# The first batch of each stage normalised and transposed inside the last body of the preceding stage

### Which function is being tuned?

```python
# layer 0: gated memory
mp = memory @ W_mem.T
ctx = softmax(x @ mp.T / sqrt(512)) @ mp
x = rmsnorm(x + sigmoid([x, ctx] @ W_gate.T + b_gate) * ctx) * norm_w
# layers 1 and 2: gated cross attention (16 heads of 64) and feed-forward (2048 wide)
q = layernorm(x, ln_q) @ Wq / 8;  k, v = split(media @ Wkv)
x = x + tanh(attn_gate) * (softmax(mask(q @ k.T)) @ v) @ Wo
x = x + tanh(ff_gate) * gelu(layernorm(x, ln_ff) @ W1) @ W2
# layer 3: two experts "l" and "v", chosen token by token by vm
h = rmsnorm(x, ln_in)
q, k, v = split(where(vm, h @ v_qkv, h @ l_qkv));  q, k = rotary(q, k)
x = x + where(vm, ctx @ v_dense, ctx @ l_dense)      # ctx = causal attention of q, k, v
x = x + cross_attention(rmsnorm(x, ln_post_cross), encoder_outputs) @ cdense
m = rmsnorm(x, ln_post_attn)
x = x + where(vm, mlp_v(m), mlp_l(m))                # silu(m @ gate) * (m @ up) @ down
```

### What was edited?

At six borders (G to A1, A1 to F1, F1 to A2, A2 to F2, F2 to Q3, C3 to Ml) the next stage's batch 0 is normalised, transposed and split by the last body of the stage before, so the separate `TR`, `norm` and split at the head of each stage go. At the border to Q3 only `xn` moves; `xnv` with its transposes stays. In G the norm that ends layer 0 for batch 3 moves into A1's first body. In A1 and A2 the norm of a later batch runs between the splits of the queries. GpSimd instead of VectorE zeroes `kbd` and `vbd`, after its splits of that stage's weights. The reciprocal square root takes three Newton steps instead of four. VectorE's bodies in A are unrolled, and TensorE's bodies in F are one loop. The diff is cut to its core.

```diff
@@ GpSimd
-            split(0, ahead)
+            done = 0
+            for l in "12":
+                if "A" + l in phases:
+                    upto = index_of["wo" + l, 7] + 1
+                    split(done, upto)
+                    done = upto
+                    if l == "1":
+                        pool.wait_ge(kst_stored, 32 * 3)
+                        zero(kbd, k_zeroed)
+                        pool.wait_ge(g_added, B * T)
+                        zero(vbd, v_zeroed)
+                    else:
+                        pool.wait_ge(y_done, y0["F1"] + FF * B)
+                        zero(kbd, k_zeroed)
+                        zero(vbd, v_zeroed)
+            split(done, ahead)
@@ TensorE, phase_G
-                pe.wait_ge(g_gated, B * T)
+                pe.wait_ge(xn_ready, xn0["G"] + 1)
+                for k in range(KT):
+                    pe.wait_ge(g_gated, (B - 1) * T + k + 1)
+                    for t in range(T):
+                        last = nc.tensor.transpose(ring[:, (g0 + 2 + k) % 4, t * P:(t + 1) * P],
+                                                   xn[:, t, k * P:(k + 1) * P], ident[:])
+                    last.then_inc(g_xT_full, 1)
@@ TensorE, phase_A
                     TO(0, n, m, at["TO0"], at["S0"] + 4)
-                    if not last:
-                        TR(ph, n + at["TR"], m + at["TR"], xn0[ph] + b + 2)
+                    TR(ph, n + at["TR"], m + at["TR"], xn0[ph] + b + 1)
...
-                TR(ph, start, start, xn0[ph] + 1)
-                Q(0, start, start, 4)
+                if l == "1":
+                    pe.wait_ge(g_xT_lo, B * KT)
+                Q(0, start, start, 0)
@@ TensorE, phase_F
-                    if not last:
-                        TR(ph, n + FF, m + FF, xn0[ph] + b + 2)
+                    TR(ph, n + FF, m + FF, xn0[ph] + b + 1)
                     down(FF - 1, n)
-                TR(ph, start, start, xn0[ph] + 1)
-                with pe.Fori(0, B - 1) as b:
-                    body(b, start + 4 + b * 20, start + 4, False)
-                body(B - 1, start + 4 + (B - 1) * 20, start + 4, True)
+                with pe.Fori(0, B) as b:
+                    body(b, start + b * 20, start)
@@ TensorE, phase_Q3
-                TR("Q3", start, start, xn0["Q3"] + 1)
-                TR("Q3", start + 4, start + 4, None, xnv)
+                TR("Q3", start, start, xn0["Q3"] + 1, xnv)
@@ TensorE, phase_C3 (phase_M loses its TR ahead of the loop)
-                    if not last:
-                        pe.wait_ge(scores_copied, copied0["C3"] + b * 8 + 8)
-                        pe.wait_ge(xn_ready, xn0["C3"] + b + 2)
-                        for k in range(KT):
-                            transposes(n + k0, m + k0, xn, k)
-                        k0 += 4
+                    pe.wait_ge(scores_copied, copied0["C3"] + b * 8 + 8)
+                    pe.wait_ge(xn_ready, xn0["C3"] + b + 2)
+                    for k in range(KT):
+                        transposes(n + k0, m + k0, xn, k)
+                    k0 += 4
@@ VectorE, rsqrt
-                for _ in range(4):
+                for _ in range(3):
@@ VectorE, phase_G (tail is now memory_norm)
-                        tail(b - 1)
+                        memory_norm(b - 1)
...
+                    else:
+                        dve.wait_ge(x_done, xd0["G"] + T)
+                        norm(0)
                     for t in range(T):
                         dve.wait_ge(g_gate, b * T + t + 1)
...
-                tail(B - 1)
+                for k in range(KT):
+                    dve.wait_ge(g_xT_hi, (B - 1) * KT + k + 1)
+                    step(nc.vector.tensor_copy(xT[0][:, k, :], xn[:, k, :]))
+                    settle()
+                    nc.vector.tensor_tensor(xT[1][:, k, :], xn[:, k, :], xT[0][:, k, :].bitcast(F32),
+                                            ALU.subtract).then_inc(g_xT_lo, 1)
@@ VectorE, phase_A
+                def Q_and_norm(n, m, b):
+                    moments(lambda t: tile_of(b, t))
+                    q_lo(n, m, 0)
+                    inverse(1e-5, False)
+                    q_lo(n, m, 1)
+                    normalise(b)
+                    q_lo(n, m, 2)
+                    q_lo(n, m, 3)
...
-                    if not last:
-                        split_T(n + at["TR"])
+                    split_T(n + at["TR"])
                     body.scores = copied0[ph] + b * 8 + 4
                     S(b, n + at["S1"], m + at["S1"])
+                    if l == "1" and b == 0:
+                        memory_norm(B - 1)
+                    if b == B - 2:
+                        dve.wait_ge(x_done, xd0[ph] + T)
                     if not last:
-                        Q(n + at["Q2"], m + at["Q2"])
+                        Q_and_norm(n + at["Q2"], m + at["Q2"], (b + 2) % B)
                     TO(n + at["TO1"], m + at["TO1"])
-                    if prefetch:
-                        norm(b + 2)
                     residual(b, gate, y0[ph] + b * 8 + 8)
 
                 dve.wait_ge(x_done, xd0[ph])
-                norm(0)
-                for part in kbd + vbd:
-                    nc.vector.memset(part[:].bitcast(F32), 0.0).then_inc(kv_zeroed, 1)
-                split_T(start)
-                Q(start + 4, start + 4)
-                norm(1)
...
+                Q_and_norm(start, start, 1)
+                for b in range(B):
+                    body(b)
@@ VectorE, phase_F (last body; the others are as before)
+                for j in range(FF):
+                    hidden(b, n, j)
+                    if j == FF // 2:
+                        if l == "1":
+                            norm(0)
+                        else:
+                            norm_rms(0, "l")
+                if l == "1":
+                    split_T(n + FF)
+                else:
+                    norm_lo(xT, n + FF, start + FF, PARAMS.index("L3_xattn_ln_in_w"))
+                residual(b, gate, y0[ph] + b * FF + FF)
@@ VectorE, phase_Q3
-                norm_rms(0, "lv")
-                norm_lo(xT, start, start, g)
-                norm_lo(xTv, start + 4, start + 4, g)
+                for t in range(T):
+                    ins = nc.vector.tensor_scalar(xnv[:, t, :], tile_of(0, t), wrs[:, 1, t:t + 1], None, ALU.mult)
...
+                norm_lo(xTv, start, start, g)
@@ VectorE, phase_C3 (phase_M loses its norm and split ahead of the loop)
                     if prefetch:
                         norm_rms(b + 2)
+                    elif not last:
+                        dve.wait_ge(x_done, xd0["C3"] + T)
+                        norm_rms(0, "l")
```

More of the change, by code:

```diff
@@ L236, in a_layout @@
             at, n = {}, 0
-            for name, k in (("S0", 4), ("Q1", 4), ("TO0", 8)) + (() if last else (("TR", 4),)) \
-                    + (("S1", 4),) + (() if last else (("Q2", 4),)) + (("TO1", 8),):
+            for name, k in (("S0", 4), ("Q1", 4), ("TO0", 8), ("TR", 4), ("S1", 4)) \
+                    + (() if last else (("Q2", 4),)) + (("TO1", 8),):
                 at[name] = n
@@ L381, in load_kv @@
                 sp.wait_ge(vst_stored, 32 * 2)
-                sp.wait_ge(kv_zeroed, 4 * (li + 1))
+                sp.wait_ge(k_zeroed, 2 * (li + 1))
                 for b in range(B):
-                    n = start + 8 + (b - 1) * 36
+                    n = start + 4 + (b - 1) * 36
                     if b:
@@ L415, in _ @@
             else:
-                sp.wait_ge(x_done, 1 + sum(B * T for ph in phases if ph not in ("K0", "Q3")))
+                sp.wait_ge(x_done, xd0[phases[-1]] + B * T)
             for b in range(B):
@@ L440, in split, with zero @@
                                             ALU.subtract).then_inc(w_ready, 1)
-            split(0, ahead)
+            def zero(parts, s):
+                for part in parts:
+                    nc.gpsimd.memset(part[:].bitcast(F32), 0.0).then_inc(s, 1)
+            done = 0
[14 more added lines that the diff above has]
+            split(done, ahead)
             if "A3" in phases:
@@ L718, in body @@
                     W(1, n, at["TO1"])
-                TR(ph, start, start, xn0[ph] + 1)
-                Q(0, start, start, 4)
+                if l == "1":
+                    pe.wait_ge(g_xT_lo, B * KT)
+                Q(0, start, start, 0)
                 with pe.Fori(0, B - 1) as b:
-                    body(b, start + 8 + b * 36, start + 8, False)
-                body(B - 1, start + 8 + (B - 1) * 36, start + 8, True)
+                    body(b, start + 4 + b * 36, start + 4, False)
+                body(B - 1, start + 4 + (B - 1) * 36, start + 4, True)
             def phase_F(l):
@@ L744, in down, with body @@
                     last.then_inc(y_done, 1)
-                def body(b, n, m, last):
+                def body(b, n, m):
                     up(0, n, m)
@@ L796, in phase_Q3 @@
                 pe.wait_ge(counted, 3)
-                TR("Q3", start, start, xn0["Q3"] + 1)
```

(148 more changed lines are left out.)

61 lines of the change are left out of this document (35 added, 26 removed).

### What does the profiler show before the change?

One profiled execution on the slowest core, in us unless ns is written; L12 is line 12 of the kernel. 1 busy time (PEld: TensorE's weight loads), 2 busy tenths in 40 slices (PEclk: granted clock), 3 DMA queues, 4 the chain that ended last, 5 costly groups with the idle time before them and its releaser, 6 DMA issues.

```text
span 3309.8 us, 39471 instructions
## 1 busy us (share of the span) xinstructions
PE 2738.6 (83%) x12882; PEld 2236.2 (68%) x12883; DVE 1680.2 (51%) x3598; ACT 815.8 (25%) x1720; POOL 684.1 (21%) x752
## 2 busy tenths in 40 slices
PE   6967888699996888689997897888886565999977
PEld 5856676577774767577775775777775453888866
DVE  4566666433226665633234664866775766223221
ACT  3222222011111222211110211755662221111111
POOL 7310000700040000510023003533443214000430
PEclk9868989799997888899998998999998786999989
DMA  7200000300010001200001234422331001000111
GB/s 243 85 16 7 13 13 23 95 0 0 0 42 13 13 13 35 73 17 0 0 24 53 83 114 152 152 77 85 106 99 38 13 0 54 13 0 0 58 39 51
DMA packets 153589, 158.30 MB, mean 48 GB/s; under 512 B 44800, under 2 KB 94592, under 8 KB 153472
## 3 DMA queue, kind: packets, MB, share of 16 engines
q1 hardware_dynamic: 106112, 114.33, 11.3%
q10 hardware_dynamic: 47232, 42.42, 3.8%
q0 software_dynamic: 128, 0.13, 0.0%
HBM read 117.52 MB, written 39.32 MB: 47 GB/s over the span
## 4 chain that ended last, share of the span: by engine, by line
PE 61%; DVE 16%; issue 13%; POOL 6%; ACT 2%; DMA 1%; ACTq 1%; DVEq 0%; POOLq 0%
PE ring L486 13%; PE ring L488 12%; PE ring L487 12%; PE y_psum L486 8%; PE y_psum L487 7%; PE y_psum L488 7%; POOL p L450 5%; PE ring L508 2%; DVE bst L1350 1%; DVE pT_lo L1326 1%; DVE xT_hi L1389 1%; DVE nt L1339 1%; DVE xT_lo L1391 1%; DVE mx L1738 1%; DVE sm L1727 1%
## 5 line engine op out<-in xcount | busy, mean ns | idle before, releaser
L437 POOL TENSOR_SCALAR wa_hi<-stage 128x512 fp32r<-128x512 f32 x154 | 101.7, 660 | 2009.8 <-PE ring L488 1402.9
L486 PE MATMUL ring<-xT_hi,wa_hi 128*128 128x512 f32 x764 | 315.6, 413 | 124.0 <-DVE sc L1514 54.5
L1570 DVE CAST hT_hi<-hf 128x512 fp32r<-128x512 f32 x128 | 55.4, 433 | 508.2 <-PE y_psum L488 479.0
L488 PE MATMUL ring<-xT_hi,wa_lo 128*128 128x512 f32 x764 | 309.6, 405 | 0.0
L487 PE MATMUL ring<-xT_lo,wa_hi 128*128 128x512 f32 x764 | 309.0, 404 | 0.0
L486 PEld LDWEIGHTS ring<-xT_hi,wa_hi 128*128 128x128 f32 x764 | 151.5, 198 | 164.0 <-DVE sc L1514 55.4
L450 POOL TENSOR_TENSOR p<-p,rec 128x128 f32<-128x128 f32 (+3 forms) x256 | 184.2, 721 | 239.9 <-DVE rec L1678 237.6
L508 PE MATMUL ring<-ident,xn 128*128 128x128 f32 x464 | 79.1, 332 | 181.6 <-DVE xn L1376 49.7
L1130 ACT ACTIVATE hf<-ring 128x512 f32<-128x512 f32 x128 | 76.6, 599 | 596.8 <-PE ring L488 542.3
L439 POOL TENSOR_TENSOR wa_lo<-stage,wa_hi 128x512 fp32r<-128x512 f32 x154 | 208.5, 1354 | 12.8
L508 PEld LDWEIGHTS ring<-ident,xn 128*128 128x128 f32 x464 | 67.8, 173 | 195.1 <-issue 96.3
(11 more groups left out here) (303 smaller groups left out, 7291.5 us busy)
## 6 DMA issues: line engine op xcount, KB each, us to landing
stage<-in_weights SPq DMA_DIRECT2D x228, 256.0 KB, 2.6
q<-scratch_q SPq DMA_DIRECT2D x128, 128.0 KB, 2.6
k<-scratch_k SPq DMA_DIRECT2D x128, 128.0 KB, 2.7
x<-in_x ACTq DMA_DIRECT2D x4, 1024.0 KB, 6.3
scratch_v<-v_out_hi ACTq DMA_DIRECT2D x16, 256.0 KB, 2.0
scratch_v<-v_out_lo ACTq DMA_DIRECT2D x16, 256.0 KB, 2.1
scratch_q<-qk_out_hi ACTq DMA_DIRECT2D x16, 256.0 KB, 2.3
scratch_q<-qk_out_lo ACTq DMA_DIRECT2D x16, 256.0 KB, 2.5
```

What stands on the lines that cost most here:

```text
L486: nc.tensor.matmul(o, l[0], r[0], start=first, stop=False)
L488: return nc.tensor.matmul(o, l[1], r[0], start=False, stop=last)
```

### How fast was the old version?

| | us |
|---|---|
| median of 3 runs | 3307.15 (3302.05 to 3308.7) |
| the profiled execution's own time | 3311.62 |
| its span | 3309.8 |
| TensorE matmuls (PE) busy | 2738.6 (83%) |
| VectorE (DVE) busy | 1680.2 (51%) |
| ScalarE (ACT) busy | 815.8 (25%) |
| GpSimd (POOL) busy | 684.1 (21%) |
| chain that ended last: PE, DVE, issue, POOL | 61%, 16%, 13%, 6% |

### What was predicted before the run?

TensorE sets the pace, idling at six borders for VectorE's residual, norm and split. Borders 115 us, batch 1's norm 10, Newton step 5, clock 5 sum to 135 us saved: 3172 us, range 3142 to 3208.

### What happened to the run time?

The edit saved 4.0% of the run time.

The changed kernel takes 3171.91 us (median of 4 runs, 3170.18 to 3177.04), against 3304.6 us before: a ratio of 0.9604, 95% interval 0.9583 to 0.9624. The forecast was 3172 us. The profiled execution took 3170.18 us, its span 3168.3 us.

What follows compares the result with a forecast made beforehand.

Steps and rivals of the forecast that it cites:

- the borders lay open with 175 us: At the six stage borders TensorE idles 116.5 us ahead of first transposes, plus 24 us transposes and 34 us waits behind them.
- 60 us of it would remain: Of the borders' 175 us, 60 us stay, about 11 after the memory stage, 13 at Q3, 10 in C3; borders give 115.
- C3 would pay about 10 us for the norm: In C3 the moved norm enters a body that VectorE already bounds, so about 10 us of that border remain.
- a moved batch costs a last body only 2 us of transposes and 2 to 3 us of splitting: In last bodies, transposes remain at about 2 us each while the clock is up, with 2 to 3 us splitting behind.
- the norm of batch 1 between the query splits saves about 10 us: Norm of batch 1 moves from ahead of the scores, where TensorE waits up to 12.3 us; saves about 10 us.
- one Newton step fewer saves about 5 us: Wherever a norm is still on the chain, one Newton step fewer gives about 5 us.
- a warm clock saves about 5 us: Matmuls that no longer start slow after a gap give about 5 us.
- The strongest way to the other side: Weights and keys become the new wait, eating all 135 us; norms lengthen last bodies by 10: 3317 us; slower 0.02.

### Why was the prediction right in its sum, and which steps missed?

The main cause of the gain is that TensorE no longer stands still at the six borders. The gaps there between the last matmul of a stage and the first of the next fell from 175.1 to 27.2 us, while the stages grew by 7 us. With five of the six borders put back, and all else left changed, the kernel took 3265.5 us instead of 3170.5 us, 95.0 us of the gain. The sixth, behind the memory stage G, shortened its gap from 32.7 to 12.5 us in the trace; it was not put back, so its share is read from the trace alone, and 3.6 us of it go with the Newton step (with four steps again the gap is 16.1 us).

**That the borders lay open with 175 us: right**, 175.1 us by the timelines.

**That 60 us of it would remain: right in sum.** What remains is 12.5 us behind the memory stage (11 forecast) and 11.5 us ahead of Q3 (13 forecast), 10.0 and 9.7 us in the last bodies of A1 and A2, 5.5 us at the end of F1 (2.3 us in its last body and a gap of 3.2 us), 2.5 us in F2's last body and 4.4 us in C3, 56 us together, which leaves 119 us by the traces. By the runs the five borders (95.0 us) and the sixth (20.2 us in the trace) make 115 us, the forecast's number. That the sum came so close is luck, as two of its terms were wrong in opposite directions.

**That C3 would pay about 10 us for the norm: missed in size.** The norm takes VectorE 7.5 us at the end of C3's third body. With this border put back VectorE idles 4.3 us at that place until TensorE has finished the body, so only about 3.2 us of the norm push into the last body, where TensorE waits 4.3 instead of 1.2 us for the first scores. The transposes and the split add about 2 us: the last body took 52.7 us, with the border put back 47.4 us. C3 grew by 4.4 us between the two kernels, and this border alone put back cost 24.0 us (21 us of it at the border by the trace), not the 26.8 us of its gap less 10.

**That a moved batch costs a last body only 2 us of transposes and 2 to 3 us of splitting: missed in A1 and A2.** There the 2.2 us of transposes and 2.06 us of waiting for the split were followed by a stretch at a lower granted clock: 0.72 in place of 1.00 in A1, where nearly the same matmuls (104 and 105) took 24.0 instead of 17.4 us, and 0.77 in place of 1.00 in A2 (22.5 instead of 17.8 us). The trace of the kernel before showed this price behind the transposes of five of the six other bodies of A1 and A2.

**That the norm of batch 1 between the query splits saves about 10 us: right.** The two waits of TensorE for the scores at the heads of A1 and A2 fell from 12.2 to 6.0 us each. With this norm and the Newton step both undone the changed kernel was 37.5 us slower, with the Newton step alone undone, on another chip, 27.6 us, a difference of 9.9 us.

**That one Newton step fewer saves about 5 us: missed.** With four steps again the changed kernel took 3198.09 us, 27.6 us more. About 9 us of it are longer waits of TensorE for norms and for the hidden tiles behind them, 3.6 us behind G and 5.3 us in F1 and F2, and about 5 us more are mostly a lower clock there, which differs from run to run. Another 13.6 us are in A3, which computes no such root: there VectorE waits 14.2 us in three jumps of its loop, while its code is fetched again. The kernel before waits 7.4 us there and the changed kernel not at all, which is about the 7.0 us that A3 gained. The forecast had no term for that.

**That a warm clock saves about 5 us: not settled.** F1's first 21 us run at a granted clock of 1.00 instead of 0.87, but the last bodies of A1 and A2 lose 6.6 and 4.7 us to a slower clock, so whether the clock gave anything in sum is open.

**The strongest way to the other side: did not come.** It was that weights and keys come too late and eat the whole gain. TensorE waited for a weight at these borders once, 1.1 us at Q3, and for keys not at all. GpSimd's splits did bite in another way. F1 now starts while they run, so that the norm in its first body falls beside them, and TensorE waited 7.1 us for a hidden tile (`hT_lo`) that VectorE writes behind that norm; with that norm moved behind the splits the longest such wait was 1.8 us and F1 was 5.7 us shorter.

So the time was met because misses of opposite sign cancelled: C3 cost less than forecast and the Newton step and A3's loop gave more, while the two stretches at a lower clock and F1's wait took it back. The parts do not add up one by one: five borders 95.0 us, the sixth 20 us and the two other parts 37.5 us make 153 us, more than the 133 us between the kernels, partly because the 11 us of A3 within the 37.5 us exceed the 7 us that A3 had to lose, and because 3.6 us behind G are counted in the sixth border and in the Newton step. Some 12 us of the overlap stay unexplained.

### What carries over to other kernels?

At a border between stages, count the idle time from the last matmul of one to the first of the next, not the wait for one operation, and look for a stretch in the body before in which the engine that prepares the next tile waits anyway. Place the moved transposes where TensorE has other work until the split is done: here 2 us of waiting behind them cost another 6.6 and 4.7 us of lower clock, and the trace of the kernel before had shown that price in its own bodies with such transposes. In F1 and F2 of that kernel, where other matmuls follow the transposes at once, the clock over the next 24 us was 0.93 to 1.00; giving A1 and A2 such work was not tried. When a stage starts earlier, look at what still runs then: weight splits on GpSimd made a Newton step of VectorE's norm three times as long (1.9 instead of 0.6 us).

### What did the runs show of the hardware that was not expected?

- A loop's jump back can cost its engine nothing or up to 4.8 us. The same loop of VectorE in A3 had none of it in the changed kernel, 7.4 us in three jumps before, and 14.2 us with one Newton step more, with 8, 23 and 22 packets of the instruction queue within the stage. One packet of 8 KB starts within each wait of 2.4 to 2.6 us, and two within each of 4.6 to 4.8 us.
- TensorE's granted clock fell after 2.2 us of transposes and 2.06 us of idling, from 0.97 in that stretch to 0.72 on average over the next 24 us. The kernel before shows 0.72 to 0.79 behind five of six such places in A1 and A2, and 1.00 behind the sixth. The two levels between which it moves are 1.2 and 2.4 GHz (the Trainium skill, "TensorE: Matmul & The Clock Gate", Part 1); matmuls of 512 columns start 0.43 and 0.23 us apart in these traces, which agrees.
- VectorE's operations on 128x4 elements took 0.16 to 0.17 us alone and 0.54 and 1.13 us beside GpSimd's splits, where they ended together with a GpSimd operation.
